# Scores of the second attention in five full steps a group, a gate by tanh, and sums of the last loop on TensorE

### What does this kernel compute?

```python
# layer 1, feed-forward (the weights are integers with a scale per row)
g = jnp.einsum('bsh,ih->bsi', hidden_state, Wg)     # 512 -> 2048
u = jnp.einsum('bsh,ih->bsi', hidden_state, Wu)
h = jax.nn.silu(g) * u
return jnp.einsum('bsi,hi->bsh', h, Wd)             # 2048 -> 512
# layer 2, causal attention: 32 heads of 16, 8 key heads, 512 tokens
scores = jnp.einsum('bhtd,bhsd->bhts', q, k) / math.sqrt(HD)
scores = scores + mask[None, None, :, :]
attn = jax.nn.softmax(scores, axis=-1)
y = jnp.einsum('bhts,bhsd->bhtd', attn, v)
# layer 3, end: a row per batch, from its last token, is gated into every token
gate = jax.nn.sigmoid(x @ gate_w + gate_b)
out = x + gate * broadcast
return layer_norm(out, out_gamma, out_beta)
```

### What was edited?

The scores of a group are cut into five steps, each of which fills its two banks: blocks of 384 and 128 columns share a bank. Three slots hold five steps; the second half begins nine steps after the first. Both banks of a step now share one semaphore count. The values run ahead of a step's scores. The gate's silu becomes a tanh on ScalarE and a multiplication on VectorE, which stands, as the one by the up product, behind the slot's second step. At the start the tokens come tile by tile, most constants later, and four weight pieces of the values later; the last weights of the first batch are read back within the slots. The transposes of the next batch's input use four banks. In the last loop two sums move from VectorE to TensorE (an identity times each addend), with a copy on ScalarE; eight rows share four banks.

```diff
-SKEW = 10
-NSTEP = KV1 * NQUAD + 16
+STEPS1 = [[(1, (0, 1), 0)]] + [[(2, (n,), 0), (0, (n,), 3 * P)] for n in range(2)] + [[(3, (n,), 0)] for n in range(2)]
+STEPS2 = [[(0, (n,), 0)] for n in range(2)] + [[(1, (n,), 0), (3, (n,), 3 * P)] for n in range(2)] + [[(2, (0, 1), 0)]]
+NQUAD = len(STEPS1)
+STEP0, SKEW = 5, 9
+NSTEP = KV1 * NQUAD + 13
...
-    lo = (s - STEP0) * PER_SLOT
-    return [i for i in range(lo, lo + PER_SLOT) if 0 <= i < NSTEP]
+    lo, hi = (max(0, (5 * (s_ - STEP0) + 2) // 3) for s_ in (s, s + 1))
+    return [i for i in range(lo, hi) if i < NSTEP]
...
-MEASURE_X, NORM_X, FRONT_X = 30, 36, 43
+FRONT_X, HALVES_X, BANKS_X = (42, 43, 44, 45), (44, 44, 45, 46), ("T0", "T1", "P0", "P1")
...
-                        act.activation(silu[:, m % 2, :], ps["P0"][:, :], ACT.Silu, scale=gsc[:, m:m + 1])\
+                        act.activation(silu[:, m % 2, :], ps["P0"][:, :], ACT.Tanh, scale=ghalf[:, m:m + 1])\
...
+                    dve.scalar_tensor_tensor(silu[:, m % 2, :], silu[:, m % 2, :], 1.0, ps["P0"][:, :], ALU.add, ALU.mult)\
...
-                    if n < NB:
+                    if n < NB and s % 12 >= 8:
                         product_out(n, s)
                     if c >= 0:
                         for i in steps[1:]:
                             step(c, i)
+                    if n < NB and s % 12 < 8:
+                        product_out(n, s)
...
+                    for block, ns, at in STEPS1[x_]:
+                        w = (block + 1) * P
+                        last = dve.reduce_max(row_max[:, g % 2, block, heads_of(ns)].rearrange("p (b n) -> p b n", n=len(ns)),
+                                              psT[:, :, at:at + len(ns) * w].rearrange("p b (n s) -> p b n s", s=w), AX_X)
...
             def step(n, c, s, i, half):
+                if i is not None and values_at(i):
+                    values(c, *values_at(i))
                 if i is not None and quad2(i):
                     scores_T(c, i)
...
-                if values_at(i):
-                    values(c, *values_at(i))
...
-                    dve.scalar_tensor_tensor(z, fin_h[:, new % 4, :], pd_shift[:, new:new + 1], z, ALU.subtract, ALU.add)\
-                        .then_inc(*fin_sum.hit(new))
...
-                    dve.scalar_tensor_tensor(z, z, var_eps[:, n:n + 1], x3_, ALU.subtract, ALU.add).then_inc(*fin_out.hit(old))
...
+                    pe.matmul(dst[:, :], ident[:, :], fin_h[:, k % 4, :], start=True, stop=False)
+                    pe.matmul(dst[:, :], ident[:, :], fin_place(k)[1], start=False, stop=True).then_inc(*fin_sum.hit(k))
...
+                    pe.matmul(dst[:, :], ident[:, :], x3_, start=True, stop=False)
+                    pe.matmul(dst[:, :], ident[:, :], z, start=False, stop=True).then_inc(*fin_back.hit(old))
```

More of the change, by code:

```diff
@@ L39 @@
 HEADS1 = [(q, n) for q in range(2) for n in range(2)]
[L40 to L45, removed]
+STEPS1 = [[(1, (0, 1), 0)]] + [[(2, (n,), 0), (0, (n,), 3 * P)] for n in range(2)] + [[(3, (n,), 0)] for n in range(2)]
+STEPS2 = [[(0, (n,), 0)] for n in range(2)] + [[(1, (n,), 0), (3, (n,), 3 * P)] for n in range(2)] + [[(2, (0, 1), 0)]]
+NQUAD = len(STEPS1)
+MASKS, MASK_AT = (0, 1, 3, 2), (1, 3, 3, 4)
 K_STEPS = 4
@@ L149, in first_pieces @@
 def first_pieces():
-    out = {("pro",): [("u", j) for j in range(RING)] + [("w", BIG_V, k) for k in range(4)]}
+    out = {("pro",): [("u", j) for j in range(RING)]}
     for g in range(KV0):
@@ L371, in down_bank, with heads_of, probs_of, tokens_at @@
             return YB[t % 2] if q == NQ - 1 else "Y0"
[L373 to L378, removed]
+        def heads_of(ns):
+            return slice(0, 4) if len(ns) == 2 else slice(ns[0], ns[0] + 3, 2)
+        def probs_of(j):
+            return {0: probs0, 1: probs13[:, :, 0:3 * P], 2: probs2, 3: probs13[:, :, 3 * P:4 * P]}[j]
         def raw(r):
             return (raw_a if r % RAW < 2 else raw_b)[:, r % 2, :]
-        const_in, act_const_in = sem("s_const_in"), sem("s_identr")
+        const_in, act_const_in, ident_in = sem("s_const_in"), sem("s_identr"), sem("s_ident_in")
+        x0_in = [count(f"tile{t}", 1, step=16) for t in range(NT)]
         pool_const = sem("s_pool_const")
         x_in = [count(f"x_in{n}", NB // 2, step=16) for n in range(2)]
+        def tokens_at(n):
+            return n // 2 - (n % 2 == 0)
         x2_out, x2_in = count("x2_out", NB, step=16), count("x2_in", NB, step=16)
@@ L432, in build @@
         gate_mm, up_mm = count("gate_mm", NB, NM), count("up_mm", NB, NM)
-        silu_done, h_f, h_hi, h_lo = (count(k, NB, NM) for k in ("silu", "h_f", "h_hi", "h_lo"))
+        tanh_done, silu_done, h_f, h_hi, h_lo = (count(k, NB, NM) for k in ("tanh", "silu", "h_f", "h_hi", "h_lo"))
+        scales = sem("s_scales")
         down, down_acc = count("down", NB, NQ, NT), count("down_acc", NB, NQ, NT)
@@ L505, in build @@
         fin_in = [count(f"fin_in{n}", NB // FIN_RING + 1, step=32) for n in range(FIN_RING)]
-        fin_sent = [count(f"fin_sent{n}", NB // FIN_RING + 1, NT, step=16) for n in range(FIN_RING + 1)]
+        fin_sent = [Count(s_.sem, NB // FIN_RING + 1, NT, step=16, after=1) for s_ in x0_in]
         fin_bc, fin_shift = count("fin_bc", NB), sem("s_fin_shift")
@@ L654, in row_feed @@
                     sp.dma_start(bcw[:, :, :], bc_w).then_inc(row_in, 16)
[L656 to L662, removed]
+            for t in range(NT):
+                sp.dma_start(X[0][:, t, :], x[0, t * P:(t + 1) * P, :]).then_inc(*x0_in[t].hit(0))
+                if t == 0:
+                    sp.dma_start(ident[:, :], identity).then_inc(ident_in, 16)
+            for r in range(2):
                 piece_in(r)
             tables(0)
-            decay_in(0, 0)
+            for r in range(2, RAW):
+                piece_in(r)
             for n in range(NB + 1):
@@ L709, in _ @@
                             first(("slot", s))
+                            if q == NQ - 1 and i < 8:
+                                k = UNITS_A + UNITS_C + 8 * q + i
+                                slot = slot_of[0, k]
+                                sp.wait_ge(*unit_out[slot].need(unit_out[slot].dims[0] - 1))
+                                next_unit(n, k)
                             if s == SLOTS - 1:
-                                for slot in range(RING):
-                                    sp.wait_ge(*unit_out[slot].need(unit_out[slot].dims[0] - 1))
                                 for k in range(4):
@@ L826, in mask_group @@
                 g, x_ = quad2(i)
[L827 to L833, removed]
+                for m, (j, at) in enumerate(zip(MASKS, MASK_AT)):
+                    if at == x_:
+                        corner = probs_of(j)[:, :, 0:P]
+                        pool.wait_ge(*exp_done.need(c, g, x_))
+                        pool.affine_select(out=corner, in_=corner, compare_op=ALU.is_ge, fill=0.0, base=0,
+                                           pattern=[[0, 4], [1, P]], channel_multiplier=-1).then_inc(*masked.hit(c, g, m))
             for n in range(NB + 1):
@@ L1049, in step @@
                     g, x_ = quad2(i)
-                    j, nh, m = pair_heads(S2_BANKS, x_)
-                    w = S - j * P
-                    if (x_ == 0 or S2_BANKS[2 * x_ - 1][0] != j) and c * KV1 + g >= 1:
+                    j, ns, _ = STEPS2[x_][0]
+                    if x_ in (0, 2) and c * KV1 + g >= 1:
                         g_, c_ = (g - 1, c) if g else (KV1 - 1, c - 1)
[L1055 to L1059, removed]
+                        act.wait_ge(*pv1.need(c_, g_, x_ // 2))
+                    act.wait_ge(*score2.need(c, g, x_))
+                    dst = {0: probs0, 1: probs13, 2: probs2}[j]
+                    act.activation(dst[:, heads_of(ns), :].rearrange("p (b n) i -> p b n i", n=len(ns)),
+                                   psE[:, :, :].rearrange("p b (n i) -> p b n i", n=len(ns)), ACT.Exp).then_inc(*exp_done.hit(c, g, x_))
+                at = SLOT_OF[i]
                 if prepare_at(i) is not None:
@@ L1122, in _ @@
                         act.wait_ge(*gate_mm.need(n, m))
-                        act.activation(silu[:, m % 2, :], ps["P0"][:, :], ACT.Silu, scale=gsc[:, m:m + 1])\
-                            .then_inc(*silu_done.hit(n, m))
+                        if n == 0 and m == 0:
+                            act.wait_ge(scales, 2)
+                        act.activation(silu[:, m % 2, :], ps["P0"][:, :], ACT.Tanh, scale=ghalf[:, m:m + 1])\
+                            .then_inc(*tanh_done.hit(n, m))
                     if n == 0:
                         first(("slot", s))
-                    if n + 1 < NB and 0 <= s - FRONT_X - 1 < NT:
-                        t = s - FRONT_X - 1
-                        front_high("xa", n + 1, t, PB[t % 2], XnT)
+                    for t in range(NT):
+                        if n + 1 < NB and s == HALVES_X[t]:
+                            if t == 0:
```

(113 more changed lines are left out.)

156 lines of the change are left out of this document (83 added, 73 removed).

### What does the profiler show before the change?

How to read it: one execution, slowest core, us unless ns; L and a number is a source line. 1 busy time by engine, 2 the same in 40 slices (tenths; PEclk the granted TensorE clock), 3 DMA queues, 4 the chain that set the end, 5 groups by cost and what they waited for, 6 DMA issues and landing times.

```text
span 4229.4 us, 51038 instructions
## 1 busy us (share of the span) xinstructions
PE 3652.6 (86%) x18024; PEld 2669.3 (63%) x18024; DVE 2536.3 (60%) x4206; ACT 1602.0 (38%) x2364; POOL 1352.8 (32%) x1637
## 2 busy tenths in 40 slices
PE   6878899999999999999999999999999999967640
PEld 4756676577756776577757776677657775643310
DVE  5644567556664666556664666466755666465459
ACT  4422334524253434434353434433452425323112
POOL 2421442235312541245213531244223531211125
PEclk9989999999999999999999999999999999966765
DMA  6456433254324533353325442443325432231213
GB/s 232 169 193 244 159 134 141 77 203 152 127 91 149 176 116 131 122 181 130 143 79 183 140 164 71 174 140 135 140 77 198 155 120 91 99 104 70 110 40 119
DMA packets 173752, 578.98 MB, mean 137 GB/s; under 512 B 14679, under 2 KB 14935, under 8 KB 168126
## 3 DMA queue, kind: packets, MB, share of 16 engines
q1 hardware_dynamic: 169806, 568.37, 37.8%
q10 hardware_dynamic: 3696, 7.34, 0.5%
HBM read 490.19 MB, written 84.93 MB: 136 GB/s over the span
## 4 chain that ended last, share of the span: by engine, by line
PE 62%; DVE 20%; issue 6%; ACT 5%; POOL 4%; DMA 2%; SPq 0%; DVEq 0%; ACTq 0%; POOLq 0%
PE ps_P L1731 24%; PE ps_Y L1731 10%; PE ps_E L1731 6%; PE ps_O L1731 4%; PE ps_O L1917 4%; DVE row_max L1399 3%; PE ps_T L1883 3%; PE ps_T L1731 3%; POOL pT_lo L813 3%; DVE pf L1288 2%; PE ps_E L1901 2%; DVE ps_T L1396 2%; DVE stats L1195 1%; ACT pT_hi L943 1%; DVE stats L1658 1%
## 5 line engine op out<-in xcount | busy, mean ns | idle before, releaser
L1731 PE MATMUL ps_P<-XnT_hi,w_ring 128*128 128x512 f32 x3328 | 1086.2, 408 | 68.8 <-DVE XnT_lo L1171 14.5
L1731 PEld LDWEIGHTS ps_P<-XnT_hi,w_ring 128*128 128x128 f32 x3328 | 611.7, 192 | 255.2 <-issue 99.8
L1731 PE MATMUL ps_P<-XnT_lo,w_ring 128*128 128x512 f32 x1664 | 661.9, 398 | 0.0
L813 POOL TENSOR_TENSOR pT_lo<-pf,pT_hi 128x512 fp32r<-128x512 f32 x320 | 411.4, 1293 | 300.7 <-ACT pT_hi L943 296.1
L1057 ACT ACTIVATE probs<-ps_E 128x1024 f32<-128x1024 f32 (+2 forms) x384 | 339.1, 883 | 422.2 <-PE ps_E L1901 287.9
L831 POOL TENSOR_SCALAR_AFFINE_SELECT probs<-probs 128x512 f32<-128x512 f32 x256 | 163.2, 638 | 990.2 <-ACT probs L1057 989.9
L1399 DVE TENSOR_REDUCE row_max<-ps_T 128x2 fp32r<-128x768 f32 (+3 forms) x384 | 401.9, 1047 | 13.2
L885 POOL TENSOR_TENSOR hT_lo<-hf,hT_hi 128x512 fp32r<-128x512 f32 x128 | 164.6, 1286 | 645.3 <-ACT hT_hi L943 645.3
L1731 PEld LDWEIGHTS ps_P<-XnT_lo,w_ring 128*128 128x128 f32 x1664 | 318.9, 192 | 71.7
L1731 PE MATMUL ps_Y<-w_big,hT_hi 128*128 128x512 f32 x896 | 332.5, 417 | 26.4 <-DVE y_acc L1422 12.6
L804 POOL TENSOR_TENSOR sines<-swapped,sinT 128x512 f32<-128x512 f32 x160 | 214.3, 1340 | 380.2 <-ACT swapped L943 374.1
(11 more groups left out here) (285 smaller groups left out, 7099.4 us busy)
## 6 DMA issues: line engine op xcount, KB each, us to landing
w_ring<-split_dram SPq DMA_DIRECT2D x412, 512.0 KB, 3.4
w_big<-split_dram SPq DMA_DIRECT2D x64, 2048.0 KB, 7.7
dec<-decay SPq DMA_DIRECT2D x32, 1024.0 KB, 4.9
split_dram<-w_ring SPq DMA_DIRECT2D x58, 512.0 KB, 4.3
split_dram<-w_big SPq DMA_DIRECT2D x36, 512.0 KB, 4.3
wo1w<-split_dram SPq DMA_DIRECT2D x8, 2048.0 KB, 7.7
gatew<-split_dram SPq DMA_DIRECT2D x7, 2048.0 KB, 9.9
X<-x SPq DMA_DIRECT2D x8, 1024.0 KB, 10.6
```

The costliest lines, as they stand in the source:

```text
L813: pool.tensor_tensor(pT[1][:, k % 4, :], pf[:, k % 2, :], pT[0][:, k % 4, :].bitcast(F32), ALU.subtract).then_inc(*p_lo.hit(n, g, k))
L1731: last = pe.matmul(dst, stat[s_], mov[m_], start=first_ and k == 0, stop=last_ and k == n - 1)
```

### How fast was the old version?

| | before |
|---|---|
| median of three runs | 4232.41 us (4232.01 to 4233.1) |
| the profiled execution: time, span | 4231.18 us, 4229.4 us |
| busy in the span: TensorE, VectorE, ScalarE, GpSimd | 86%, 60%, 38%, 32% |
| chain of work that ended last: TensorE, VectorE, issue, ScalarE, GpSimd | 62%, 20%, 6%, 5%, 4% |
| 0 to 60 us: TensorE busy | 29.30 us |
| 1040 to 1220 us: TensorE, VectorE, ScalarE busy | 167.33, 118.87, 73.29 us |
| 3650 to 3900 us: TensorE, VectorE busy, granted clock | 188.22, 150.60 us, 0.73 |
| 3900 to 4230 us: TensorE, VectorE busy, granted clock | 126.36, 207.50 us, 0.63 |
| last loop, one tile to the next in the chain (4144.37 to 4149.05 us) | 4.68 us |

### What happened to the run time?

Faster: a run takes 2.4% less time than it did.

The changed kernel took 4126.41 us (median of four runs, 4118.63 to 4128.73), against 4232.21 us for the kernel before in the same session. The ratio is 0.9756 with a 95% interval of 0.9741 to 0.9771: about 106 us less. The profiled execution took 4128.73 us, with a span of 4126.9 us.

The account below looks back on a forecast made before the run. It took TensorE to set the slot stage's pace, held up by VectorE's row maxima and ScalarE's exponentials. Gains of 90 + 15 + 10 + 20 = 135 us, less 15 us for waits elsewhere, gave 4112 us, between 4040 and 4185.

Parts of the forecast that it names:

- the term for the slots: 48-slot stage shared by feed-forward and attention: 13 us less a batch over seven batches, 90 us in all.
- TensorE's 16 us of waits a batch: Slots: TensorE waits 9.3 us for VectorE's row maxima and 6.5 us for ScalarE's exponentials; most should come back.
- the tanh saves the table loads: Slots: a tanh sharing the exponential's table removes ScalarE's table loads around the gate products, 23 us in the stretch.
- its multiplication costs something: Slots: 16 extra VectorE operations of about 0.75 us each reduce the recovered waits to 13 us a batch.
- The attention of the last batch: Runs alone, bound by the chain through VectorE at about 19 us a group; five steps for six bring 15 us.
- The last loop: Two VectorE operations become four TensorE products; a tile falls from 4.67 to about 4.0 us, 20 us less over 32 tiles.
- The start: Start of the kernel: loading the constants later and the moved weight loads bring 10 us.
- the 15 us taken off for waits elsewhere: Whole kernel: 15 us deducted from the summed 135 us gain for waits that come back elsewhere.
- The rival with 4285 us: Low clock in last loop, 7 us a tile (75 us more); slots gain nothing, VectorE's additions eating waits; slower: chance 0.08.

### Why the time fell by 106 us, and where the forecast was off

**The main cause is the five full steps.** With VectorE's work on the feed-forward products in its old place, between the slot's steps, the kernel took 4194.5 us with six steps a group and 4121.8 us with five: 73 us of the 106. The six steps were put back with what belongs to them (the values behind a step's scores, a semaphore count for each bank), so the 73 us are not parted among these. They lie in the slots, where feed-forward and attention share TensorE (228.2 against 221.2 us a batch, seven times: 49 us), and in the last batch's attention, which runs alone (237.9 against 216.4 us, with what leads to it). In the slots of the fourth batch TensorE waited 12.3 us for the row maxima with six steps and 9.2 us with five, and 2.5 us and not at all for the exponentials. The rest of the gain is read from the traces before and after: 18 us in the last loop, 14 us between one batch's slots and the next's, about 5 us in the first batch. Of these only the last loop was tried further.

**The forecast was 4112 us, the measured time 4126 us: the direction held, and the term for the slots was too large.** It gave 90 us, from 13 us a batch; the traces show 42 us, 6 a batch. The step that failed was that most of TensorE's 16 us of waits a batch would come back, since full steps cut eight round trips from scores through maxima to scores. In the fourth batch's slots TensorE's idle time fell only from 19.3 to 13.9 us. The wait for the exponentials did go, from 6.5 to 2.3 us. The wait for the maxima stayed, 8.8 us before and 8.0 us after, and a wait of 2.3 us for the multiplication behind the tanh came in. How far the steps shorten that wait depends on VectorE's other work: with the tanh, its multiplication and the old place, five steps lowered it from 12.3 to 9.2 us; with silu put back, five steps had 7.7 us where the kernel before had 8.8. The rest stayed: there are fewer steps, but a full one takes VectorE longer, 1.87 us of masks and maxima against 1.56 us, and its banks stay closed for that time. With the mask additions left out, which shortens that round trip and takes 23.5 us of additions a batch from VectorE, the kernel took 4029.2 us, the wait fell to 1.2 us and the slots to 211.6 us a batch. So the limit that the forecast took for removed was still there.

**That the tanh saves the table loads held, and that its multiplication costs something held too, but they cancel.** The loads went from 145 to 18. With silu put back the kernel took 4128.7 us, the same, and TensorE's wait for the exponentials rose from 2.3 to 5.7 us in a batch: that wait went by the tanh more than by the values' new place, which stayed. With the tanh kept and only the multiplication left out it took 4095.3 us. Thus the multiplication costs 31 us and the saved loads are worth about as much. The forecast's 13 us a batch leave at most 3 of the 16 us for the multiplication; leaving it out shortened the slots by 3.3 us a batch (221.8 to 218.4), so this term was about right, and what fell short were the waits.

**The attention of the last batch was forecast at 15 us and gave 23.5 us.** The forecast saw it bound by the chain through VectorE, and TensorE's wait for the maxima did fall, from 43.7 to 32.9 us. About as much came from what the forecast left out: TensorE's busy time there fell from 126.1 to 113.1 us for the same columns of products, as its granted clock rose from 0.63 to 0.71.

**The last loop was forecast at 20 us and gave 18 us, by another path.** The forecast took 4.0 us a tile. The loop ran at a granted clock of 0.96, and at the full clock TensorE's four full-precision products of 0.86 us follow one another in 3.4 us; the chain shows 3.3 to 3.4 us a tile. But the faster loop then waits for the loads of its ring: with most of these left out it took 128.3 us instead of 138.8 us. About 10 us of a gain of 28 was given back to the loads.

**The start gave about 5 us for the 10 forecast**, and the 14 us between the batches' slots were not forecast at all; the transposes of the next batch's input, which now have four banks, lie there, but this part was not tried alone. With six steps put back the stretch between the slots stayed as short, so the steps did not bring it. That the total came within 14 us of the forecast is in part luck: the slots gave 48 us less than forecast, and the 15 us taken off for waits elsewhere, the 14 us between the slots and the last attention's 8.5 us more made up for most of it.

**The rival with 4285 us did not come about.** (Its own terms, 75 us more in the last loop and 25 us less at the start and in the last attention, give 4282 us.) It wanted the lower clock throughout the last loop, and VectorE's added operations to eat the whole gain of the slots. The loop ran at a granted clock of 0.96, and the slots gained 42 us.

**The place behind the slot's second step is no part of the gain.** With that work on the feed-forward products put back between the slot's steps, and five steps kept, the kernel took 4121.8 us against 4126.4. With six steps it even costs 59 us (4253.7 against 4194.5 us): ScalarE copies the hidden values at the beginning of a slot, ahead of that slot's exponentials, and this copy waited 40.2 us a batch for VectorE instead of 18.3. TensorE then waited 9.9 us for exponentials instead of 2.5, and ran partly at a lower clock (0.96 over the slots instead of 0.99). With five steps ScalarE's copy waits 40.0 us as well, but TensorE's wait for the exponentials stays at 2.3 us; three slots hold five steps and not six, which may be the slack, but that was not tried.

### What carries over to other kernels?

When scores go through another engine and back into the same two banks, filling the banks lowers the number of round trips and lengthens each: count the other engine's time per trip (here 1.56 and 1.87 us), not only the trips, before the waits are booked as gone. Here the wait fell by a quarter (12.3 to 9.2 us) where only the steps changed. To find what such a wait is worth, shorten the trip by leaving out one operation; here that brought 97 us, nearly as much as the whole change. Two edits can depend on each other, so undo them in all four combinations before naming a cause: here one of them was worth 73 or 127 us, depending on the other.

### What did the runs show of the hardware that was not expected?

TensorE's granted clock fell in the middle of the slots of the kernel with six steps and the products' work behind the second step, though the engine was busy nine tenths of the time. The view by stretches of 4 us there (length, busy time of PE, PEld, DVE, ACT, POOL, then clock, DMA share and GB/s):

```profile
1624.00:1628.00 4.00, 3.73 (x18) 2.35 (x16) 3.15 (x5) 0.60 (x1) 0.00 (x0) 1.00 0.39 131
1628.00:1632.00 4.00, 2.65 (x11) 1.84 (x12) 2.00 (x3) 1.46 (x3) 1.27 (x1) 0.86 0.00 0
1632.00:1636.00 4.00, 4.00 (x15) 3.06 (x13) 3.65 (x6) 0.00 (x0) 0.00 (x0) 0.50 0.02 6
1636.00:1640.00 4.00, 3.82 (x15) 2.09 (x14) 2.36 (x4) 0.28 (x1) 0.00 (x0) 0.79 0.00 0
```

At the end of a stretch in which TensorE was busy for 2.65 of 4 us the clock falls (0.86 over that stretch); in the next it stands at 0.50, the lower level of 1.2 GHz, and the engine shows as busy throughout. Over the 239 us of these slots the granted clock was 0.96 and TensorE busy 217.7 us, against 0.99 and 208.6 us with the products' work between the steps. So about 9 of the 11.6 us that this batch's slots lost show as TensorE's own work taking longer, and few as waits. In the kernel before, a stretch of 4 us with the same 2.65 us (1602 to 1606 us) kept the full clock, so which pauses bring the clock down stays open:

```profile
1602.00:1606.00 4.00, 2.65 (x15) 1.53 (x13) 3.67 (x6) 0.63 (x1) 1.28 (x1) 1.00 0.49 161
```
